# Reordered ends and start of two attention layers, and four single exps taken from the score bank in layer 1

## The chip, the cores and the metric

One core of a Trainium2 chip runs the whole program in one launch. The metric is the device time of the core in microseconds (us). Five engines work side by side, each through its own program in its own order: TensorE (PE: matrix products; PEld: its weight loads), VectorE (DVE), ScalarE (ACT), GpSimd (POOL) and SyncE (SP, which issues DMAs). They meet only at semaphores that the program sets and waits for.

## What is computed

Two layers of gated cross attention and a feed-forward block each, in fp32. `x` is 2 x 1024 x 256; the context has 77 keys; there are 16 heads of 16.

```
x = x + tanh(g_xattn[0]) * attention_0(layernorm(x), ctx, bias, causal mask)     # bias is 2 x 16 x 1024 x 77
x = x + tanh(g_ffn[0])   * experts(layernorm(x))     # 8 experts, each token goes to the one with the largest gate logit
x = x + tanh(g_xattn[1]) * attention_1(layernorm(x), ctx)                        # no bias, no mask
x = x + tanh(g_ffn[1])   * (layernorm(x) @ M + bias)  # a filter in the frequency domain, folded into one 256 x 256 matrix M
```

Attention is `softmax(q k / 4 + bias) v`, then an output product with `wo`. The softmax divides by the sum after the product with the values: the values' block carries a column of ones.

## The kernel before

**Tiles and units.** The 2048 tokens are 16 tiles of 128. A tile's attention has two units, an even one and an odd one, of 8 heads each; so a layer has 32 units. `attention_steps` (line 231) makes one step per unit on each engine, first written out, then as a loop, then written out for the last units and for eleven steps more, in which what is still in flight is finished. One step holds work of units and tiles of different age. The scores of unit u come first on TensorE. Its transposed weights come two steps later (`LAG_T`), the product with the values three steps later (`LAG_V`), and what follows the attention (a layernorm, its transposes, and the product with the gate weights in layer 0 or with `M` in layer 1) up to eleven steps later.

**TensorE's step** (line 504). Scores of the unit into both banks of `score_ps` (L517 in layer 1, L521 in layer 0). On even steps the transposes of a finished tile's attention output (L534) and the next tile's query product (L480). Transposes of the weights of two units ago (L547). On even steps the post product (L557, gate or `M`) and the output product (L565), both into `out_ps`. The product with the values of three units ago (L579). On odd steps the transpose of the normed residual (L591) and, last, the transpose of the next but one tile's normed input (L473).

**VectorE's step** (line 1161) in layer 1: on odd steps `lower` (L1154, the low halves of the queries), the residual (L1084) and the final sum (L1097); then the maximum over each of 8 heads (L1136), the subtraction of it from all scores, written to `s_sb` (L1145), statistics, and the division (L1109, L1119). On even steps the next input is summed (L985) and normed (L1015).

**ScalarE's step** (line 740) in layer 1: on even steps the copy of the transposed input (`keep_xT`, L707) and of the transposed output (L749); the exp of the unit before, one instruction over all 616 columns (L765); on even steps the query copies (L720, L721) and their partial copies (L727); the copy of the transposed weights to `pt_sb` (L707); on odd steps the copy of the transposed residual (L707). In layer 0 the exp is already split: four heads one by one with the maximum as a bias (L761), and one instruction over the other four, from which GpSimd has subtracted the maximum (L924). There VectorE has moved the scores out of the bank while adding the attention bias (L1132).

**The score banks** are free for the next unit when VectorE has read them: TensorE waits for `s_taken` ahead of L517 and L521.

**Start.** TensorE transposes the weights, the context and the small weights (L498, L500), projects keys and values (L435, L449) and the first tile's query. GpSimd adds the mask's penalty to the attention bias, two instructions a tile (`penalize`, L905), four ahead of its loop; SP loads the bias in halves of 1232 KB (L297). VectorE scales the rows of the output biases (L1066) ahead of its loop.

**Between the layers.** After layer 0 VectorE makes the routing (L1236 to L1301): counts per expert, the slot of each token, one-hot tables `hi_hot` and `lo_hot` (L1274 to L1280), from which TensorE finds the row of each slot (L631), and `tile_e`, the expert of each of 23 tiles (L1286 to L1289). SP waits for `tile_e` (semaphore `slots`) to load each tile's expert weights (L354). GpSimd gathers the tokens with an indirect DMA (L859). The experts (L663, L674) follow, and their results come back through memory (L865, L399).

The lines that the change touches: 489 to 596 (TensorE's start and step), 618 to 643 (routing, idle matmuls), 733 to 765 (ScalarE), 900 to 957 (GpSimd), 1057 to 1147 (VectorE's start, `leave`, `softmax`) and 1252 to 1289 (routing).

## Time and profile before

| | us |
|---|---|
| three runs | 532.78, 533.9, 536.87 (median 533.9) |
| the profiled execution | 537.13 |
| its span, first to last instruction | 535.3 |
| TensorE products busy | 482.4 (90%) |
| VectorE busy | 295.9 (55%) |
| ScalarE busy | 224.4 (42%) |
| GpSimd busy | 202.8 (38%) |

The profile is of one execution. A busy share is over the whole span, while each stage has its own limit: the expert loop alone keeps TensorE busy for 173 of 175 us and leaves VectorE at 41. Products are pipelined and their ends modelled, so that two neighbours can overlap in the rows. PEclk is TensorE's granted clock as a share of 2.4 GHz; 0.5 is 1.2 GHz.

### The profile page before, as it was taken

To read this page: it belongs to the slowest core of one execution; us is meant where nothing else is said; L and a number is where in the kernel's file an instruction comes from. 1 tells how busy PE (TensorE), PEld (TensorE's weight loads), DVE (VectorE), ACT (ScalarE), POOL (GpSimd) and SP (SyncE) were. 2 spreads that over 40 slices of the span, in tenths; PEclk is the share of its full clock that TensorE was granted. 3 is DMA by queue.
4 is the path that set the end of the run, shared out by engine and by line. 5 is a ranking of instruction groups with operands and counts; after the bars stand their busy time and mean duration, and the time that the engine had idled before them with its cause. 6 is when DMAs were issued, how large, how long until landed. Compare 5 with 4: busy or idle time off the path is not lost.

```text
span 535.3 us, 10847 instructions
## 1 busy us (share of the span) xinstructions
PE 482.4 (90%) x3281; PEld 429.6 (80%) x3282; DVE 295.9 (55%) x687; ACT 224.4 (42%) x613; POOL 202.8 (38%) x302
## 2 busy tenths in 40 slices
PE   2879999999986969999999999999599999999875
PEld 1757888888774859999999999998489888899763
DVE  0568988889743733421221222221689998898742
ACT  1248777767741103122221112210367666566430
POOL 4299777877411022322222222211322434243131
PEclk9999999999985779999999999999789999999996
DMA  7999605016062055665556556522200000000000
GB/s 189 276 314 312 210 21 169 20 47 218 20 209 70 1 206 194 202 209 185 180 201 212 204 209 195 185 82 81 97 1 1 11 21 10 20 11 21 21 20 31
DMA packets 50810, 65.35 MB, mean 122 GB/s; under 512 B 4926, under 2 KB 42298, under 8 KB 50778
## 3 DMA queue, kind: packets, MB, share of 16 engines
q1 hardware_dynamic: 44954, 56.09, 33.2%
q0 software_dynamic: 2416, 6.43, 3.4%
q10 hardware_dynamic: 3408, 2.44, 1.4%
q8 instruction: 17, 0.28, 0.2%
q14 instruction: 15, 0.12, 0.1%
HBM read 57.73 MB, written 7.21 MB: 121 GB/s over the span
## 4 chain that ended last, share of the span: by engine, by line
PE 73%; DVE 11%; DMA 5%; issue 4%; ACT 3%; SPq 2%; POOL 1%; DVEq 0%; ACTq 0%; POOLq 0%
PE o_ps L674 15%; PE o_ps L579 10%; PE score_ps L663 8%; PE pt_ps L663 7%; PE out_ps L565 5%; PE pt_ps L547 5%; PE in_ps L480 5%; PE out_ps L557 4%; PE score_ps L521 4%; DMA wide<-in_fside_Bx16xSxS_dram 2%; PE out_ps L534 2%; PE score_ps L517 2%; PE pt_ps L461 2%; DVE mx_sb L1136 2%; DMA xn_sb<-normed_x,row_u 1%
## 5 line engine op out<-in xcount | busy, mean ns | idle before, releaser
L674 PE MATMUL o_ps<-wide,hT 128*128 x368 | 83.3, 379 | 0.7 <-DVE ys_sb L1319 0.7
L579 PEld LDWEIGHTS o_ps<-vblk,pt_sb 124*128 124x128 f32 x640 | 80.0, 194 | 1.7
L579 PE MATMUL o_ps<-vblk,pt_sb 124*128 124x51 f32 x640 | 78.8, 270 | 0.0
L674 PEld LDWEIGHTS o_ps<-wide,hT 128*128 128x128 f32 x368 | 68.1, 190 | 9.4 <-issue 1.1
L707 ACT ACTIVATE pt_sb<-pt_ps 124x640 f32<-124x640 f32 x64 | 44.9, 701 | 32.8 <-PE pt_ps L547 32.4
L865 POOL DMA_INDIRECT expert_y<-ys_sb,row_u x23 | 23.2, 1010 | 82.3 <-DVE ys_sb L1319 82.3
L859 POOL DMA_INDIRECT xn_sb<-normed_x,row_u x23 | 22.3, 971 | 71.9 <-PE in_ps L649 52.6
L873 POOL TENSOR_TENSOR po_ve<-po_mv,power 128x1 f32<-128x1 f32 x32 | 7.0, 219 | 111.9 <-DVE po_mv L1203 111.9
L547 PE MATMUL pt_ps<-cst,s_sb 128*124 128x128 f32 x320 | 46.8, 278 | 1.2 <-ACT pt_sb L707 1.2
L663 PEld LDWEIGHTS score_ps<-xnT_sb,w_sb 128*128 128x128 f32 x384 | 46.7, 199 | 1.5 <-ACT xnT_sb L707 1.0
L663 PE MATMUL score_ps<-xnT_sb,w_sb 128*128 128x128 f32 x384 | 46.9, 283 | 0.6 <-ACT xnT_sb L707 0.6
L905 POOL TENSOR_TENSOR wide<-wide,rt_sb 128x616 f32<-128x616 f32 (+1 forms) x32 | 44.6, 1398 | 7.4 <-DMA wide<-in_fside_Bx16xSxS_dram 7.4
L547 PEld LDWEIGHTS pt_ps<-cst,s_sb 128*124 128x124 f32 x320 | 37.0, 141 | 8.0 <-ACT s_sb L765 5.6
L663 PEld LDWEIGHTS pt_ps<-xnT_sb,w_sb 128*128 128x128 f32 x352 | 41.0, 192 | 1.2 <-ACT xnT_sb L707 0.7
L663 PE MATMUL pt_ps<-xnT_sb,w_sb 128*128 128x128 f32 x352 | 41.2, 275 | 0.5 <-ACT xnT_sb L707 0.5
L480 PE MATMUL in_ps<-xnT_sb,wq_sb 128*128 128x128 f32 x256 | 37.7, 294 | 1.5 <-ACT xnT_sb L707 1.4
L707 ACT ACTIVATE xnT_sb<-in_ps 128x256 f32<-128x256 f32 x55 | 21.0, 383 | 42.4 <-PE in_ps L649 28.4
L765 ACT ACTIVATE s_sb<-s_sb 128x308 f32<-128x308 f32 (+1 forms) x64 | 37.5, 586 | 3.0 <-DVE s_sb L1145 1.8
L834 ACT ACTIVATE hT<-score_ps,b1T 128x128 f32<-128x128 f32 x48 | 13.7, 368 | 57.7 <-PE score_ps L663 57.7
L1311 DVE TENSOR_SCALAR hT<-score_ps,b1T 128x128 f32<-128x128 f32 x48 | 13.5, 345 | 44.0 <-PE score_ps L663 44.0
L480 PEld LDWEIGHTS in_ps<-xnT_sb,wq_sb 128*128 128x128 f32 x256 | 33.5, 204 | 4.7 <-ACT xnT_sb L707 4.3
L565 PE MATMUL out_ps<-wo_sb,oT_sb 128*128 128x256 f32 x128 | 36.8, 413 | 0.0
(166 smaller groups left out, 850.9 us busy)
## 6 DMA issues: line engine op xcount, KB each, us to landing
w_sb<-in_L_ffn_w_dram SPq DMA_DIRECT2D x23, 1024.0 KB, 5.0
wide<-in_fside_Bx16xSxS_dram SPq DMA_DIRECT2D x8, 1232.0 KB, 12.1
wide<-in_L_ffn_w_dram SPq DMA_DIRECT2D x8, 1024.0 KB, 7.1
w_sb<-expert_y SPq DMA_DIRECT2D x8, 256.0 KB, 4.5
out_dram<-x_sb SPq DMA_DIRECT2D x16, 128.0 KB, 1.9
b2t_sb<-in_L_ffn_b_dram SPq DMA_DIRECT2D x12, 128.0 KB, 2.9
b2s_sb<-in_L_ffn_b_dram SPq DMA_DIRECT2D x11, 128.0 KB, 2.9
x_sb<-in_x_dram SPq DMA_DIRECT2D x4, 256.0 KB, 9.0
```

Of the source, the lines that this page charges most:

```text
L480: t = nc.tensor.matmul(in_ps[:, oc * P:(oc + 1) * P], wq_sb[:, ic, oc * P:(oc + 1) * P], xnT_sb[:, ic, :], start=(ic == 0), stop=(ic == DC ...
L521: t = nc.tensor.matmul(score_ps[:, h, 0:QK], qT_sb[64 * h:64 * h + 64, b, c, :], kbd[64 * h:64 * h + 64, c, b, :, :].rearrange("p h k -> p ...
L547: t = nc.tensor.transpose(ptT(w), s_sb[:, k2, w * TW:(w + 1) * TW], ident)
L565: t = nc.tensor.matmul(out_ps[:, 0:D], oT_sb[:, b, ic, :], wo_sb[:, ic, :], start=(ic == 0), stop=(ic == DC - 1))
L579: t = nc.tensor.matmul(o_ps[:, b, at:at + WH * HV], pt_sb[0:TW, kv % 2, w * P:(w + 1) * P], vblk[0:TW, b, w, c, :, :].rearrange("p h e -> ...
L663: i = nc.tensor.matmul(h_ps[parity][:, f // 4, f % 4 * P:(f % 4 + 1) * P], w1_tile[parity][:, c, f * P:(f + 1) * P], xsT_sb[:, c, :], star ...
L674: i = nc.tensor.matmul(o_ps[:, 0, 0:D], hT_sb[parity][:, f, :], w2_sb[:, bass.ds(e * (FC * D) + f * D, D)], start=(f == 0), stop=(f == FC ...
L707: nc.scalar.activation(out_, in_, ACT.Copy).then_inc(s, 1)
L765: nc.scalar.activation(s_sb[:, kk, 0:n], s_sb[:, kk, 0:n], ACT.Exp).then_inc(s["exp_done"], 1)
L859: nc.gpsimd.indirect_dma_start(out=xs_sb[t % 2], out_offset=None, in_=xn_dram, in_offset=bass.IndirectOffsetOnAxis(row_u[:, 0, t:t + 1], 0 ...
L865: nc.gpsimd.indirect_dma_start(out=y_dram, out_offset=bass.IndirectOffsetOnAxis(row_u[:, 1, t:t + 1], 0), in_=y_sb[t % 2], in_offset=None) ...
L905: nc.gpsimd.tensor_tensor(v, v, pen[:, b, bass.ds(j, 1), :].to_broadcast([P, UH, KEYS]), ALU.add).then_inc(pen_done, 1)
```

## The change

Six things are changed; the rest of the diff is semaphores and the moving of code.

1. **Layer 1, softmax.** VectorE takes the maximum negated, and adds it to the four heads of the first score bank only. ScalarE takes exp of the four heads of the second bank one by one, straight from PSUM with the maximum as its bias, and then of the other four in one instruction. TensorE's next scores wait for VectorE (`s_taken`) and for ScalarE's four reads (`s_read`). The output copy `keep_oT` of layer 1 is moved behind the exps.
2. **The ends of both layers.** In the steps after the last unit the value product and the weights' transposes come ahead of the output transposes; the post product goes to `in_ps` and doesn't wait for the output copy; short idle matmuls (`keep_warm`, 128 columns) stand ahead of some waits.
3. **The start.** The small weights are turned ahead of the first query; the last two weight matrices and the values are prepared within the first three steps; the scaled rows are made in VectorE's second step; penalties run two units ahead of VectorE instead of four, and the first waits for half of the first bias load.
4. **Routing.** `tile_e` is made right after the counts; `hi_hot` is made by GpSimd.
5. **Idle matmuls** also ahead of the routing (8), as 20 of 128 columns instead of 10 of 256 ahead of layer 1, and in its first three steps (4, 2, 6).
6. VectorE scales the mask ahead of the first statistics.

```diff
@@ TensorE
+            def keep_warm(bank, n):
+                for i in range(n):
+                    nc.tensor.matmul(bank[:, 0:P], ident, ident, start=True, stop=True)
...
+                def post(j, k, tail):
+                    m = 2 * j + (k - LAG_POST - 1) // 2
+                    if tile_on(j, m):
+                        rhs, n = (gwT, NE) if l == 0 else (m_sb, D)
+                        pe.wait_ge(s["po_ev"], m + 1)
+                        if not tail and tile_on(j, 2 * j + k // 2 - 3):
+                            pe.wait_ge(s["oT_ev"], 2 * j + k // 2 - 2)
+                        for c in range(DC):
+                            t = nc.tensor.matmul(in_ps[:, 0:n] if tail else out_ps[:, D:D + n], po_xT[:, c, :], rhs[:, c, :],
+                                                 start=(c == 0), stop=(c == DC - 1))
+                        t.then_inc(s["po_done"], 1)
...
                 def step(j, k):
+                    tail = isinstance(j, int) and 4 * j + k >= UNITS
+                    late = isinstance(j, int) and 4 * j + k > UNITS + LAG_V
+                    if late:
+                        pe.wait_ge(s["s_taken"] if l == 0 else s_read, UNITS)
...
+                    if l == 1 and isinstance(j, int) and j == 0:
+                        keep_warm(out_ps, (4, 2, 6, 0)[k])
                     if unit_on(j, k):
...
                         wait(pe, s["s_taken"], 4 * j + k)
+                        if l == 1:
+                            wait(pe, s_read, 4 * j + k)
...
+                    if l == 0 and isinstance(j, int) and 4 * j + k == 0:
+                        turn_weights(2, 4)
+                    if l == 0 and isinstance(j, int) and 4 * j + k in (1, 2):
+                        pe.wait_ge(wT_ev, 3)
+                        prepare_values(0, 4 * j + k - 1)
+                    if tail:
+                        weigh(j, k)
+                        turn_weighted(j, k)
                     if k % 2 == 0:
...
+                            if late:
+                                keep_warm(score_ps[:, 0, :], 4)
                             pe.wait_ge(s["on_done"], m + 1)
...
+                    if not tail:
+                        turn_weighted(j, k)
...
+                    if not tail:
+                        weigh(j, k)
                     if k % 2 == 1:
...
+                            if late:
+                                keep_warm(score_ps[:, 0, :], 3)
                             pe.wait_ge(s["po_xn"], m + 1)
...
+            keep_warm(score_ps[:, 0, :], 8)
             pe.wait_ge(hots_made, 1)
@@ ScalarE, step
                         if tile_on(j, m):
                             keep_xT(m)
-                        m, b = 2 * j + k // 2 - 3, (k // 2 + 1) % 2
...
+                        if l == 0:
+                            keep_oT(j, k)
...
-                        act.wait_ge(s["maxed"] if l == 0 else s["s_taken"], 4 * j + k)
-                        for h in range(QH if l == 0 else UH, UH):
+                        act.wait_ge(s["maxed"], 4 * j + k)
+                        if l == 1:
+                            wait(act, s["pt_done"], 4 * j + k - 4)
+                        for h in range(QH, UH):
                             v = s_sb[:, kk, h * KEYS:(h + 1) * KEYS]
-                            nc.scalar.activation(v, v, ACT.Exp, bias=mx_sb[:, kk, h:h + 1])
-                        if l == 0:
-                            act.wait_ge(subbed, 4 * j + k)
-                        n = QK if l == 0 else UK
-                        nc.scalar.activation(s_sb[:, kk, 0:n], s_sb[:, kk, 0:n], ACT.Exp).then_inc(s["exp_done"], 1)
+                            raw_v = v if l == 0 else score_ps[:, 1, (h - QH) * KEYS:(h - QH + 1) * KEYS]
+                            i = nc.scalar.activation(v, raw_v, ACT.Exp, bias=mx_sb[:, kk, h:h + 1])
+                        if l == 1:
+                            i.then_inc(s_read, 1)
+                        act.wait_ge(subbed if l == 0 else s["s_taken"], 4 * j + k)
+                        nc.scalar.activation(s_sb[:, kk, 0:QK], s_sb[:, kk, 0:QK], ACT.Exp).then_inc(s["exp_done"], 1)
+                    if l == 1 and k % 2 == 0:
+                        keep_oT(j, k)
@@ GpSimd
-                pool.wait_ge(rows_ready, 3)
-                add_bo(0, 0, 0)
-                add_bo(0, 1, 1)
+                if l == 0:
+                    pool.wait_ge(pen_made, 1)
+                    for c in range(2):
+                        penalize(0, 0, c)
...
+            pool.wait_ge(one_made, 1)
+            nc.gpsimd.tensor_scalar(hi_hot[:, :, 1, :], one, cst[:, C_TOKEN:C_TOKEN + 1], None, ALU.mult
+                                    ).then_inc(high_made, 1)
+            nc.gpsimd.tensor_tensor(
+                hi_hot[:, :, 0, :], one, cst[:, C_TOKEN_TILE:C_TOKEN_TILE + NT].unsqueeze(2).to_broadcast([P, NT, MT]),
+                ALU.mult).then_inc(high_made, 1)
@@ VectorE, softmax of layer 1
-                        nc.vector.tensor_reduce(mq, pv, AX_X, ALU.max).then_inc(s["maxed"], 1)
+                        wait(dve, s["exp_done"], 4 * j + k - 3)
+                        nc.vector.tensor_reduce(mq, pv, AX_X, ALU.max, negate=True).then_inc(s["maxed"], 1)
...
-                            sv, pv, mq.unsqueeze(3).to_broadcast([P, 2, QH, KEYS]), ALU.subtract
+                            sv[:, 0], pv[:, 0], mq[:, 0].unsqueeze(2).to_broadcast([P, QH, KEYS]), ALU.add
                         ).then_inc(s["s_taken"], 1)
@@ VectorE, routing
             link(nc.vector.tensor_tensor_scan(ends, cst[:, C_ONE:C_ONE + NE], n_tiles, 0.0, ALU.mult, ALU.add))
+            cmp_ = rt[:, 9:11, :].rearrange("p i n -> p (i n)")[:, 0:MT * (NE - 1)].rearrange("p (t e) -> p t e", t=MT)
...
+            nc.vector.tensor_copy(tile_e[:, 0:MT], rt[:, 11, 0:MT]).then_inc(slots, 2)
```

## Rows read from the trace of the kernel before

**Rows 1.** Stages: us; busy us of PE, PEld, DVE, ACT, POOL; clock; DMA.

```profile
147.00:172.80 25.80, 20.04 (x103) 16.17 (x103) 9.16 (x28) 7.14 (x19) 3.62 (x9) 0.69 0.44 145
...
381.00:505.00 124.00, 115.62 (x842) 107.45 (x842) 107.97 (x231) 78.20 (x171) 39.66 (x75) 0.97 0.03 12
505.00:535.30 30.30, 20.44 (x108) 15.47 (x107) 12.21 (x28) 6.41 (x15) 6.45 (x13) 0.84 0.08 27
...
520.00:530.00 10.00, 6.16 (x18) 3.66 (x18) 3.96 (x10) 1.60 (x5) 3.58 (x7) 0.77 0.09 30
```

**Rows 2.** Timeline of layer 1, odd unit to next even unit: start, length, engine, line.

```profile
463.61 0.81 PE L517 MATMUL score_ps<-kparts_sb,qparts_sb 128*128 128x308 f32 x4
...
465.18 0.79 DVE L1136 TENSOR_REDUCE mx_sb<-score_ps 128x8 f32<-128x616 f32 x1
...
466.10 0.38 PE L473 MATMUL in_ps<-cst,xn_sb 128*128 128x128 f32 x2
...
466.65 0.38 ACT L707 ACTIVATE xnT_sb<-in_ps 128x256 f32<-128x256 f32 x1
...
466.95 0.83 PE L517 MATMUL score_ps<-kparts_sb,qparts_sb 128*128 128x308 f32 x4 [0.47 <-DVE s_sb L1145]
```

**Rows 3.** The same timeline, that even unit to its odd one.

```profile
468.13 0.44 PE L534 MATMUL out_ps<-cst,on_sb 128*128 128x128 f32 x2 [0.36 <-DVE on_sb L1119]
...
469.73 0.37 ACT L720 ACTIVATE qT_sb<-in_ps,cols 128x128 f32<-128x128 f32 x1
...
471.25 0.70 ACT L707 ACTIVATE pt_sb<-pt_ps 124x640 f32<-124x640 f32 x1
...
472.61 0.81 PE L517 MATMUL score_ps<-kparts_sb,qparts_sb 128*128 128x308 f32 x4
```

**Rows 4.** All maxima of layer 1 (ns least, median, most); four exps of layer 0.

```profile
L1136 DVE TENSOR_REDUCE mx_sb<-score_ps x32: 765/800/801, 382.5 to 505.8; 128x8 f32<-128x616 f32 x32
...
145.32 1.10 ACT L761 ACTIVATE s_sb<-s_sb,mx_sb 128x77 f32<-128x77 f32 x4
```

**Rows 5.** Timeline and chain of waits (start, length, what) around routing and experts.

```profile
177.46 0.17 DVE L1254 TENSOR_TENSOR_SCAN rt_sb<-cst,rt_sb 128x8 f32<-128x8 f32 x1
...
186.35 1.62 SPq L354 DMA_DIRECT2D w_sb<-in_L_ffn_w_dram  x2
...
188.26 7.32 DMA xn_sb<-normed_x,row_u
...
196.93 5.84 PE score_ps L663 x32
...
210.98 3.57 PE score_ps L663 x32
...
368.07 2.40 DMA expert_y<-ys_sb,row_u
```

**Rows 6.** Timeline of the two ends, TensorE and VectorE.

```profile
156.96 0.99 PE L557 MATMUL out_ps<-gwT,rows 128*128 128x8 f32 x4 [0.81 <-ACT oT_sb L749]
...
157.80 2.05 PE L565 MATMUL out_ps<-wo_sb,oT_sb 128*128 128x256 f32 x4
...
159.90 0.48 DVE L1084 SCALAR_TENSOR_TENSOR x_sb<-out_ps,tg,x_sb 128x256 f32<-128x256 f32 x1 [3.57 <-PE out_ps L565]
...
161.66 0.65 PE L591 MATMUL out_ps<-cst,b2s_sb 128*128 128x128 f32 x2
...
521.77 1.81 PE L557 MATMUL out_ps<-m_sb,rows 128*128 128x256 f32 x4 [0.81 <-ACT oT_sb L749]
```

**Rows 7.** The start: timeline, and a DMA issue with its time to landing.

```profile
12.67 5.37 SPq L297 DMA_DIRECT2D wide<-in_fside_Bx16xSxS_dram  x2
...
wide<-in_fside_Bx16xSxS_dram SPq DMA_DIRECT2D x1, 1232.0 KB, 9.7
...
26.39 5.43 POOL L905 TENSOR_TENSOR wide<-wide,rt_sb 128x616 f32<-128x616 f32 x4 [7.41 <-DMA wide<-in_fside_Bx16xSxS_dram]
...
31.96 0.80 DVE L1132 TENSOR_TENSOR s_sb<-score_ps,wide 128x616 f32<-128x616 f32 x1 [6.63 <-POOL s_sb L951]
```

More of the change, by code:

```diff
@@ L614, in _ @@
             project_keys(0)
+            pe.wait_ge(small_in, 16 * 4)
+            for c in range(DC):
+                nc.tensor.transpose(pt_ps[:, 1, c * NE:(c + 1) * NE], gw_raw[:, c * P:(c + 1) * P],
+                                    ident[0:NE, 0:NE])
+            nc.tensor.transpose(pt_ps[:, 1, DC * NE:DC * NE + NE * FC], b1_raw,
+                                ident[0:NE * FC, 0:NE * FC]).then_inc(sm_done, 1)
             attend(0)
+            keep_warm(score_ps[:, 0, :], 8)
             pe.wait_ge(hots_made, 1)
@@ L639, in _ @@
             pe.wait_ge(L[1]["kbd_ready"], QH)
-            def keep_warm(n):
-                for i in range(n):
-                    nc.tensor.matmul(out_ps[:, 0:D], ident, cst[:, C_ID:C_ID + D], start=True, stop=True)
             def turn_xs(t, parity):
@@ L728, in keep_q, with keep_oT @@
                         i.then_inc(q_high, 1)
+                def keep_oT(j, k):
+                    m, b = 2 * j + k // 2 - 3, (k // 2 + 1) % 2
+                    if tile_on(j, m):
+                        act.wait_ge(s["oT_done"], m + 1)
+                        for c in range(DC):
+                            i = nc.scalar.activation(oT_sb[:, b, c, :], out_ps[:, c * P:(c + 1) * P],
+                                                     ACT.Identity, bias=cols[:, 8 + 2 * l + c:9 + 2 * l + c])
+                        i.then_inc(s["oT_ev"], 1)
                 keep_xT(0)
@@ L929, in step @@
                             rstd_in(s, m, (k // 2 + 1) % 2)
+                    if isinstance(j, int) and 4 * j + k == 1:
+                        pool.wait_ge(rows_ready, 3)
+                        add_bo(0, 0, 0)
+                        add_bo(0, 1, 1)
                     if k % 2 == 1:
@@ L1097, in leave @@
                             nc.vector.scalar_tensor_tensor(
-                                out=xt, in0=out_ps[:, D:2 * D].unsqueeze(1), scalar=tg[:, 3:4], in1=xt,
+                                out=xt, in0=bank[:, at:at + D].unsqueeze(1), scalar=tg[:, 3:4], in1=xt,
                                 op0=ALU.mult, op1=ALU.add).then_inc(s["po_read"], 1)
```

202 lines of the change are left out of this document (90 added, 112 removed).

## The prediction

> **What bounds the kernel now.** I read the busy time by stage first, then the timeline of one tile of layer 1, then the chain of waits over the short stages between the long ones. Five stages matter. The expert loop in the middle is untouched. The steady part of layer 0 is limited by TensorE, and the change only moves work around it. That leaves the start, the end of layer 0, the routing that follows, the loop of layer 1, and the last end.
>
> In the loop of layer 1 TensorE is busy 115.6 of 124 us and VectorE 108.0, ScalarE only 78.2 [rows 1]. One tile is an even and an odd unit (8 heads each). TensorE goes from an odd unit's scores to the next even unit's in 3.34 us, the last 0.47 of it waiting for VectorE's subtraction [rows 2], and from the even to the odd one in 5.66 us, 0.36 of it waiting for VectorE's divided output [rows 2, 3]. Without those waits the legs would be 2.87 and 5.30. So two engines nearly tie, and ScalarE has slack on average. The question is whether it has slack at the right moment.
>
> **Layer 1, the step that decides.** Removed: half of VectorE's subtraction (0.80 us over 616 columns, so some 0.35 per unit) and half of ScalarE's joint exp. Added: four single exps out of the score bank, four taking 1.10 us in layer 0 where the same form stands [rows 4]; those read SBUF, the new ones PSUM. No row of before has 77 columns out of PSUM. The 0.38 us copy of 256 columns from PSUM [rows 2] bounds one from above, 1.5 for four; a quarter of 1.10 bounds it from below unless PSUM is read faster, 1.0 for four. I take 1.10, the row with the same size.
>
> The new wait is what costs. The score banks are used by every unit, so TensorE may now write the next scores only when ScalarE has read the old ones. Queued behind that wait on TensorE is all its work, since it runs in program order. And ScalarE's program for an even step begins with the copy of the next tile's transposed input, and only then comes to the exps of the odd unit. That transpose is TensorE's last work of the odd step. So the order is forced: transpose, copy, four exps, scores.
>
> Odd to even, counted from the odd scores at 463.61 [rows 2]: transpose issued at +2.49, ended +2.87; copy starts at +3.04; its successor can start some 0.3 later, +3.34; four exps 1.10, +4.44; hand-over 0.06: **+4.5**, where before it was 3.34 at worst. The maximum that the exps need took 0.80 and began 1.57 after the scores [rows 2], so it is no later than +2.4 and hidden.
>
> Even to odd, counted from the even scores at 466.95 [rows 2, 3]: the output transpose at +1.18, or +0.82 without its wait; ScalarE then has the query copies (1.60 after that transpose), two partial copies of them and the copy of the transposed weights (3.12 after it, 0.70 long), so the exps of the even unit can start at about +4.6 and end at +5.6: **+5.6**, against 5.30 of TensorE alone. Moving the output copy behind the exps lengthens neither leg; it fits in the slack before the query copies.
>
> A full tile is then 10.1 us. Before, the 32 maxima started from 382.5 to 505.8 [rows 4], 123.3 us for 31 units, 7.95 a tile. After: ten full tiles 101 us; the first four, which lack the copies of older tiles, about 37; the last one and a half, without new inputs, about 14. Together 152, or 29 more. Neighbouring instructions of ScalarE overlap by a little, so I take **+27**. Ends: 20, if each leg is 0.25 shorter; 32, if an exp out of PSUM costs 10% more and the legs stretch. VectorE's saving is worth nothing here, as VectorE no longer ends any wait.
>
> **Routing.** The table of experts per tile is made at the end of VectorE's chain, and SP's first weight load is issued at 186.35; the gather of tokens issued at 188.26 then lands only after 7.32 us, beside 2 MB of weights [rows 5]. After the change the table is made right behind the scan at 177.46, three short operations later, so SP's two loads go out some 7 us earlier and are over by then. An uncontended indirect transfer of the same size took 2.40 [rows 5]; I take 3, which saves 4.3. Then TensorE has no idle gap before the experts. In the gap it fell to the lower of its levels, and the first hidden product took 5.84 us against 3.57 later [rows 5]: 2.3 more, and 0.4 on the transposes. The two one-hot products that move to POOL (0.55 and 0.41 on VectorE) run beside the other one-hots, and TensorE is busy with other products until 186; if POOL were three times slower they would still be ready. Gain **7**, ends 4 (gather 5 us, clock as before) and 9.
>
> **End of layer 0.** From 147 to 172.8 TensorE is at a mean clock of 0.69 [rows 1]. The gate product goes to a bank of its own and no longer waits for the output copy: the output product started 0.84 us after it [rows 6], and this stands on the chain for two tiles, 1.7. The last weighting product goes ahead of the output transposes: the residual was done at 160.38, and the next transpose had to wait for TensorE until 161.66 [rows 6], 1.2. Against it: the weighting and transposes now stand before the output transposes of two earlier tiles, up to 1.6, most of which later waits absorb. Gain **3**, ends 1 and 5. The idle matmuls (4 ahead of an output transpose, 3 ahead of a normed one, 8 after the end) run where TensorE waits, at most 0.9 us each group, and hide under the wait for VectorE; without it they would cost that.
>
> The clock fell in this end while TensorE kept waiting for half a microsecond to a microsecond at a time (0.81 us ahead of the gate product in [rows 6]), so I keep the lower level. The Trainium skill ("TensorE: Matmul & The Clock Gate", Part 1) states that the engine starts throttled and that activity releases it. By that page the idle matmuls could hold the level: the output product at 1.11 instead of 2.05 and its neighbours likewise, some 3 us more over both ends, and the sum would be +10 instead of +13. I keep the row, since seven short matmuls fill little of 25 us.
>
> **The last end.** The same three edits; the product with the filter matrix took 1.81 us ahead of the last output product [rows 6], and the weighting product leaves the chain too. 505 to 535.3 had a clock of 0.84 [rows 1]. Gain **4**, ends 2 and 5.
>
> **Start.** The first bias half lands 9.7 us after 12.67, at 22.4, not both at 26.3; four penalties (5.43) ran before VectorE's first addition at 31.96 [rows 7]. After: half the bias and one penalty, so that addition could go at 24. But the values' products, the scaled rows (3 products and a reduction on VectorE, nearly 3 us) and two weight turns move between the first units on TensorE, VectorE, ScalarE and POOL; the small weights' turn now stands ahead of the first query on TensorE, behind DMAs that SP issued last. I count these as equal by the fifth unit. Gain **0**, ends 2 lost and 4 won. In steady layer 0 a penalty is now two units ahead instead of four, 7 us, which covers its 1.4. The idle matmuls at the start of layer 1 stand in the wait for the first queries: nothing, or 1 either way.
>
> **Sum.** 27 - 7 - 3 - 4 - 0 = +13. The profiled execution took 537.1 us (span 535.3 and 1.8 around it), near the slowest of the three runs; on it the sum gives 550, on the median of 533.9 it gives **547**.
>
> **Rivals.**
> 1. Gains and loss cancel: layer 1 loses 20 to 24 and the ends and routing give 19 to 24, so 529 to 539. For: every gain has an upper end that a warm clock would reach. Against: all must come together. 0.17.
> 2. Faster: the odd-to-even leg stays at 3.3 us or less, because the exps get through before the copy matters, and VectorE's relief brings the tile to TensorE's 8.2 or just under. Then layer 1 gives 0 to 5, and the whole is 515 to 520. It decides at 3.3 us on that leg. For: ScalarE is idle 37% of layer 1. Against: the transpose and the copy of rows 2 stand ahead of the exps in program order, and 2.87 + 0.17 is already spent when the copy starts. 0.15.
> 3. The clock falls inside layer 1. TensorE would be busy about 8 of 10.1 us. At 62% busy, from 520 to 530, the mean clock was 0.77 [rows 1]. If a third of fourteen tiles ran their 8 us of products at half rate, some 4 to 5 us each beyond the wait, that is 20 more: 565 to 570. 0.05.
>
> **How the numbers follow.** My forecast, layer 1 lengthened and the gains as summed, spans 539 to 557 and has 0.63. With rival 1 the range 531 to 557 holds about 0.78. Faster by over 1% (about what a measurement of this kernel can tell from no change) is rival 2 and a little of rival 1: 0.16. Within 1% is most of rival 1 and the lowest of the forecast: 0.18. Slower: 0.66.
>
> **What would show it.** Layer 1's maxima should spread over about 150 us instead of 123, TensorE's scores waiting for ScalarE's exp, about 1.6 us behind each input transpose. The first gather should land in about 3 us and TensorE start the experts without a gap. From the last scores to the end should be 24 us instead of 28. If the scores still wait for VectorE, or layer 1's tile stays near 8 us, the forecast is wrong in its main term; if the routing is no shorter, in the second.

## The result, and the profile after

The changed kernel took 553.1 us (median of 4 runs, 550.0 to 560.6) beside 533.3 for the kernel before: 1.034 times as long, 95% interval 1.024 to 1.044. The ratio leaves out the run of 560.6, counted as slow because it is over 1.5% above the fastest; it is the run that was profiled. Timed again as c1_again, it took 560.9 (560.0 to 562.9): 1.051, interval 1.043 to 1.060. The forecast was 547, range 531 to 557; the first median lies in it, the second 4 us above. Why the same kernel has two medians is part of the answer.

The profiled execution has a span of 558.4, 23.1 us of span more than the one of before. I divided both at the same marks: layer 0's first and last bias addition, the first routing operation, layer 1's first and last maximum.

| stage | before | after | forecast of the difference |
|---|---|---|---|
| start and loop of layer 0, to the last addition | 147.0 | 144.8 | 0 |
| end of layer 0 | 25.8 | 28.7 | -3 |
| routing and experts | 209.7 | 201.5 | -7 |
| loop of layer 1, 31 units | 123.4 | 158.9 | +27 |
| last end | 29.4 | 24.5 | -4 |

By windows, with the columns of [rows 1], the end of layer 0, the loop of layer 1 and the last end look like this in after:

```profile
144.80:173.50 28.70, 25.22 (x125) 22.11 (x125) 9.04 (x27) 7.01 (x19) 3.62 (x9) 0.63 0.41 131
376.00:532.00 156.00, 125.75 (x832) 117.92 (x833) 95.75 (x225) 97.81 (x294) 39.18 (x77) 0.89 0.03 9
533.90:558.00 24.10, 18.36 (x123) 15.31 (x120) 11.87 (x28) 6.89 (x19) 6.43 (x13) 1.00 0.10 34
```

Beside [rows 1], the loop has TensorE 126 of 156 us busy where it had 116 of 124; ScalarE's busy time went up by 20 and VectorE's down by 12, and neither is full. The clock is 0.89 where it was 0.97. The end of layer 0 has a lower clock than before (0.63 against 0.69), the last end a full one.

One tile of layer 1 in the timeline answers [rows 2, 3]; first from the odd unit's scores to the next even ones, then on to the odd ones:

```profile
463.01 0.80 PE L566 MATMUL score_ps<-kparts_sb,qparts_sb 128*128 128x308 f32 x4 [0.16 <-ACT s_sb L805]
...
463.94 0.80 DVE L1198 TENSOR_REDUCE mx_sb<-score_ps 128x8 f32<-128x616 f32 x1 [1.00 <-PE score_ps L566]
...
465.25 0.40 PE L622 MATMUL out_ps<-cst,b2t_sb 128*128 128x128 f32 x2
...
465.48 0.38 PE L480 MATMUL in_ps<-cst,xn_sb 128*128 128x128 f32 x2
...
465.76 0.38 ACT L743 ACTIVATE rows<-out_ps 128x256 f32<-128x256 f32 x1 [0.58 <-PE out_ps L622]
...
466.04 0.38 ACT L743 ACTIVATE xnT_sb<-in_ps 128x256 f32<-128x256 f32 x1
466.30 0.97 ACT L805 ACTIVATE s_sb<-score_ps,mx_sb 128x77 f32<-128x77 f32 x4
...
467.42 0.80 PE L566 MATMUL score_ps<-kparts_sb,qparts_sb 128*128 128x308 f32 x4 [1.56 <-ACT s_sb L805]
...
470.97 0.70 ACT L743 ACTIVATE pt_sb<-pt_ps 124x640 f32<-124x640 f32 x1
...
471.44 1.22 PE L526 MATMUL o_ps<-vblk,pt_sb 124*128 124x51 f32 x10
471.70 0.97 ACT L805 ACTIVATE s_sb<-score_ps,mx_sb 128x77 f32<-128x77 f32 x4
...
472.82 0.67 PE L566 MATMUL score_ps<-kparts_sb,qparts_sb 128*128 128x308 f32 x3 [0.16 <-ACT s_sb L805]
```

The maximum is done by 464.8, but the exps that need it start at 466.30. ScalarE copies `pt_sb` till 465.17, then waits 0.58 us for TensorE's two transposes, 465.25 and 465.48, and copies them, because those copies stand ahead of the exps in its program. TensorE then waits 1.56 us. Over the loop, this is one row of the costliest groups:

```profile
L566 PE MATMUL score_ps<-kparts_sb,qparts_sb 128*128 128x308 f32 x128 | 29.0, 354 | 30.8 <-ACT s_sb L805 30.0 <-DVE qparts_sb L1216 0.4
```

30.0 us of waiting ahead of the scores, put down to ScalarE's exps. The Trainium skill ("Perfetto Trace Analysis", section "Matmuls") says that independent groups of matmuls should rotate through different PSUM banks, so that emptying one overlaps the next. The trace fits it: here every unit uses the same score banks, and the time to empty them, one subtraction of 0.80 us behind the maximum before, now runs through ScalarE's queue. No run here rotates the banks.

Routing, answering [rows 5]:

```profile
180.62 1.63 SPq L356 DMA_DIRECT2D w_sb<-in_L_ffn_w_dram  x2
...
182.90 2.78 DVE L1345 TENSOR_TENSOR lo_hot<-cst,rt_sb 128x512 bf16<-128x512 f32 x4
...
183.08 2.10 POOL L1009 TENSOR_SCALAR hi_hot<-rt_sb,cst 128x368 bf16<-128x368 f32 x1 [14.43 <-DVE rt_sb L1341]
...
185.17 1.18 POOL L1011 TENSOR_TENSOR hi_hot<-rt_sb,cst 128x368 bf16<-128x368 f32 x1
...
186.41 0.57 PE L671 MATMUL o_ps<-hi_hot,lo_hot 128*128 128x46 bf16 x16 [1.18 <-POOL hi_hot L1011]
...
188.21 1.10 POOL L905 DMA_INDIRECT xn_sb<-normed_x,row_u  x1 [1.86 <-DVE row_u L1358]
...
191.21 0.41 PE L685 MATMUL in_ps<-cst,xn_sb 128*128 128x128 f32 x2
...
192.17 3.84 PE L699 MATMUL score_ps<-xnT_sb,w_sb 128*128 128x128 f32 x32 [0.55 <-ACT xnT_sb L743]
```

Counted from the first routing operation, the weights are issued 6.5 us earlier; the gather is in use 3.0 us after its issue, where it landed after 7.32, and the first hidden product takes 3.84, not 5.84. But the two products on POOL take 2.10 and 1.18, and TensorE waits 1.18 for the second.

The end of layer 0, answering [rows 6], with the idle matmuls (L418):

```profile
151.18 1.60 PE L526 MATMUL o_ps<-vblk,pt_sb 124*128 124x51 f32 x10 [0.80 <-ACT pt_sb L743]
...
161.12 0.48 DVE L1176 SCALAR_TENSOR_TENSOR on_sb<-o_ps,no_key,rs_sb 128x256 f32<-128x256 f32 x1
...
161.42 1.91 PE L418 MATMUL score_ps<-cst 128*128 128x128 f32 x8
...
163.13 0.63 PE L593 MATMUL out_ps<-cst,on_sb 128*128 128x128 f32 x2
```

TensorE waits 0.80 for ScalarE ahead of the value product that was moved up, and the clock falls during that product, at 152.1, 7.2 us behind the last addition, where before it fell 9.8 behind it. At 1.2 GHz the eight passes of four idle matmuls take 1.91 us, and the output transpose behind them, whose input was written by 161.6, starts at 163.13.

### The profile page after: what moved, and what is told of

It is laid out like the page before. It is cut to its first block, busy times and chain, and to the rows that moved or that the text cites. A ratio compares the mean times of both kernels' runs of the same rounds, so it can differ in the third digit from the quotient of the medians.

```text
span 558.4 us, 11244 instructions
## 1 busy us (share of the span) xinstructions
PE 497.0 (89%) x3381; PEld 447.9 (80%) x3382; DVE 285.7 (51%) x685; ACT 244.0 (44%) x741; POOL 204.6 (37%) x304
## 4 chain that ended last, share of the span: by engine, by line
PE 78%; ACT 10%; issue 6%; DMA 3%; DVE 1%; POOL 1%; ACTq 0%; SPq 0%; POOLq 0%; DVEq 0%
PE o_ps L710 14%; PE o_ps L526 11%; PE score_ps L699 8%; PE pt_ps L699 7%; PE in_ps L487 7%; PE pt_ps L510 7%; PE score_ps L566 5%; PE out_ps L608 4%; ACT s_sb L805 4%; PE score_ps L570 4%; DMA w_sb<-in_L_xattn_wq_dram 2%; PE out_ps L541 2%; PE out_ps L593 2%; ACT pt_sb L743 2%; PE out_ps L622 1%
## 5 line engine op out<-in xcount | busy, mean ns | idle before, releaser
L526 PE MATMUL o_ps<-vblk,pt_sb 124*128 124x51 f32 x640 | 81.1, 275 | 1.7 <-ACT pt_sb L743 1.7
L566 PE MATMUL score_ps<-kparts_sb,qparts_sb 128*128 128x308 f32 x128 | 29.0, 354 | 30.8 <-ACT s_sb L805 30.0
L510 PE MATMUL pt_ps<-cst,s_sb 128*124 128x128 f32 x320 | 49.5, 289 | 0.2 <-ACT pt_sb L743 0.2
L566 PEld LDWEIGHTS score_ps<-kparts_sb,qparts_sb 128*128 128x128 f32 x128 | 20.8, 209 | 35.9 <-issue 35.3
L699 PEld LDWEIGHTS score_ps<-xnT_sb,w_sb 128*128 128x128 f32 x384 | 44.7, 192 | 1.4 <-ACT xnT_sb L743 0.8
L699 PE MATMUL score_ps<-xnT_sb,w_sb 128*128 128x128 f32 x384 | 44.9, 275 | 0.6 <-ACT xnT_sb L743 0.6
L510 PEld LDWEIGHTS pt_ps<-cst,s_sb 128*124 128x124 f32 x320 | 40.1, 150 | 6.5 <-ACT s_sb L809 4.6
L1198 DVE TENSOR_REDUCE mx_sb<-score_ps 128x8 f32<-128x616 f32 x32 | 25.6, 799 | 34.7 <-PE score_ps L566 18.1
L487 PE MATMUL in_ps<-xnT_sb,wq_sb 128*128 128x128 f32 x256 | 40.8, 311 | 2.6 <-ACT xnT_sb L743 2.6
L487 PEld LDWEIGHTS in_ps<-xnT_sb,wq_sb 128*128 128x128 f32 x256 | 37.1, 222 | 5.1 <-ACT xnT_sb L743 4.8
L743 ACT ACTIVATE xnT_sb<-in_ps 128x256 f32<-128x256 f32 x55 | 21.1, 383 | 44.0 <-PE in_ps L685 24.8
```

Of the source, the lines that this page charges most:

```text
L487: t = nc.tensor.matmul(in_ps[:, oc * P:(oc + 1) * P], wq_sb[:, ic, oc * P:(oc + 1) * P], xnT_sb[:, ic, :], start=(ic == 0), stop=(ic == DC ...
L510: t = nc.tensor.transpose(ptT(w), s_sb[:, k2, w * TW:(w + 1) * TW], ident)
L526: t = nc.tensor.matmul(o_ps[:, b, at:at + WH * HV], pt_sb[0:TW, kv % 2, w * P:(w + 1) * P], vblk[0:TW, b, w, c, :, :].rearrange("p h e -> ...
L566: t = nc.tensor.matmul(score_ps[:, h, 0:QK], qparts[:, b, 2 * c + h, :], kparts[:, part, 2 * c + h, b, :], start=(part == 0), stop=(part = ...
L699: i = nc.tensor.matmul(h_ps[parity][:, f // 4, f % 4 * P:(f % 4 + 1) * P], w1_tile[parity][:, c, f * P:(f + 1) * P], xsT_sb[:, c, :], star ...
L743: nc.scalar.activation(out_, in_, ACT.Copy).then_inc(s, 1)
```

## The experiments

The times of one profile each, divided as above (us); "legs" are the medians of tiles 6 to 12 from even to odd and from odd to even scores, by their first weight load; "rise" is when TensorE's clock went up to stay, by the clock records of the trace. These begin with the first rise, and PEclk and the mean clocks count the time ahead of it as full, although equal products take twice as long there (last section).

| kernel | median, ratio to before (95%) | rise | last addition | end of layer 0 | routing, experts | loop, layer 1 | legs | last end |
|---|---|---|---|---|---|---|---|---|
| before | 533 to 534 | 27.1 | 147.0 | 25.8 | 209.7 | 123.4 | 5.64, 2.63 | 29.4 |
| c1_again | 560.9, 1.051 (1.043 to 1.060) | 25.2 | 144.3 | 28.7 | 201.8 | 158.5 | 5.40, 4.42 | 24.5 |
| c2_softmax_undone | 523.2, 0.976 (0.968 to 0.985) | 37.0 | 149.2 | 28.7 | 201.7 | 121.3 | 5.64, 2.63 | 24.8 |
| c3_softmax_alone | 575.3, 1.077 (1.068 to 1.085) | 30.0 | 147.3 | 22.1 | 209.2 | 162.9 | 5.41, 4.41 | 31.2 |
| c4_exps_first | 548.6, 1.025 (1.017 to 1.034) | 30.8 | 146.5 | 27.1 | 200.8 | 151.1 | 5.41, 4.14 | 24.5 |
| c5_odd_exps_in_step | 535.2, 1.004 (1.000 to 1.008) | 40.8 | 151.1 | 26.1 | 201.3 | 132.7 | 5.41, 3.10 | 24.5 |
| c6_both_exps_in_step | 536.6, 1.003 (0.999 to 1.007) | 31.7 | 147.0 | 28.4 | 201.9 | 132.9 | 5.09, 3.77 | 24.5 |
| c7_no_idle_in_ends | 524.9, 0.983 (0.976 to 0.990) | 41.0 | 151.3 | 26.0 | 202.2 | 121.3 | | 27.2 |
| c8_hi_hot_vector | 523.5, 0.976 (0.966 to 0.987) | 33.6 | 147.7 | 26.1 | 201.8 | 121.3 | | 24.8 |
| c9_idle_at_start | 520.0, 0.975 (0.969 to 0.980) | 27.7 | 145.1 | 26.2 | 202.5 | 121.4 | | 24.8 |
| c10_idle_in_tail | 519.3, 0.973 (0.967 to 0.979) | 31.5 | 146.7 | 21.2 | 201.4 | 122.7 | | 25.8 |
| c11_loop_clock_held | 552.2, 1.033 (1.028 to 1.039) | 31.3 | 146.8 | 28.6 | 201.8 | 147.7 | 5.40, 4.36 | 24.5 |
| c12_ends_and_start_held | 515.6, 0.964 (0.961 to 0.968) | 26.6 | 144.6 | 21.2 | 201.0 | 121.4 | | 25.2 |

### Which part costs: c1, c2, c3

c1_again is the changed kernel itself, no edit.

> The changed kernel once more, to see its layer-1 loop beside the kernel before on one chip. Theory (the order on the shared score bank, transpose of x, ScalarE's copy, four exps, next scores, lengthens each tile): 550, the 31 unit steps of layer 1 take 123.3 + 25 to 30, with the leg from an odd to an even unit at 4.3 to 4.5 us in stretches at 2.4 GHz too. Rival (the loss is the lowered clock of the first profile, where seven stretches of layer 1 stood at 1.2 GHz): in a profile with fewer such stretches the loop comes to under 123.3 + 15 and the leg to under 3.8.

The loop came to 158.5 with the clock low for some 30 us of it, so this run could not part the two; c11 does.

c2_softmax_undone:

```diff
-                            raw_v = v if l == 0 else score_ps[:, 1, (h - QH) * KEYS:(h - QH + 1) * KEYS]
-                            i = nc.scalar.activation(v, raw_v, ACT.Exp, bias=mx_sb[:, kk, h:h + 1])
...
+                        n = QK if l == 0 else UK
+                        nc.scalar.activation(s_sb[:, kk, 0:n], s_sb[:, kk, 0:n], ACT.Exp).then_inc(s["exp_done"], 1)
...
-                            sv[:, 0], pv[:, 0], mq[:, 0].unsqueeze(2).to_broadcast([P, QH, KEYS]), ALU.add
+                            sv, pv, mq.unsqueeze(3).to_broadcast([P, 2, QH, KEYS]), ALU.subtract
```

> The changed kernel with layer 1's softmax as before (VectorE subtracts all eight maxima, one exp of 616 columns, the score bank freed by VectorE alone); start, ends, idle matmuls and routing stay changed. Theory (only the softmax costs): the sum of the other parts as the first profile of the changed kernel shows them, start -2, end of layer 0 +3, routing -7.5, last end -5, so 521 to 524 and layer 1's loop within 2 us of 123.3. Rival (the rest of the change, its idle matmuls and moved queues, is what slows the loop): the loop stays over 135 and the time over 535.

523.2, loop 121.3: the softmax is the whole loss, and the rest of the change is a gain of some 10 us (8 to 17 by the interval). The window of the loop:

```profile
381.00:500.00 119.00, 111.89 (x842) 103.79 (x842) 105.54 (x227) 77.38 (x169) 41.84 (x77) 1.00 0.04 12
```

TensorE is busy 112 of 119 us and the clock is 1.00 throughout.

c3_softmax_alone is the same edit the other way round, in the kernel before.

> The kernel before with layer 1's softmax alone changed. Theory: the whole loss shows without the rest, 533 + 25 to 30, so 558 to 563. Rival (the loss needs the new ends or the idle matmuls ahead of layer 1): within 5 us of 533 to 540.

575.3, more than the theory: legs as in the full change, loop +39.5, and the clock 0.86 over it. The theory had no term for the clock; how much of the excess is the clock's, no run shows.

### Where in ScalarE's order: c4, c5, c6

c4_exps_first moves the copy of the transposed x behind the four exps:

```diff
-                    if k % 2 == 0:
+                    if k % 2 == 0 and l == 0:
                         m = 2 * j + k // 2 + 1
                         if tile_on(j, m):
                             keep_xT(m)
...
                             i.then_inc(s_read, 1)
+                    if l == 1 and k % 2 == 0 and tile_on(j, 2 * j + k // 2 + 1):
+                        keep_xT(2 * j + k // 2 + 1)
```

> The changed kernel, but on ScalarE's even steps of layer 1 the four exps that free the score bank stand ahead of the copy of the transposed x instead of behind it; no instruction is added or taken away. Theory (it is the place behind that copy that costs): the exps start about 1.4 us sooner, the odd-to-even leg falls from 4.4 to about 3.0 to 3.3, 15 to 16 such legs give 17 to 22 us, so 528 to 534. Rival (ScalarE's five exps a unit are simply too much work, or the one-bank chain scores, max, exps is as long anyway): the leg stays over 4.0, the even-to-odd leg takes back what is gained, and the time stays over 543.

The theory missed: 548.6, leg 4.14, only 0.28 shorter. That is what the rival forecast, but its reason doesn't hold, as c5 shows. The timeline of the leg says why:

```profile
465.45 0.40 PE L622 MATMUL out_ps<-cst,b2s_sb 128*128 128x128 f32 x2
...
465.89 0.38 ACT L743 ACTIVATE rows<-out_ps 128x256 f32<-128x256 f32 x1 [0.58 <-PE out_ps L622]
...
466.36 0.97 ACT L804 ACTIVATE s_sb<-score_ps,mx_sb 128x77 f32<-128x77 f32 x4
...
467.21 0.40 ACT L743 ACTIVATE xnT_sb<-in_ps 128x256 f32<-128x256 f32 x1
...
467.48 1.16 PE L566 MATMUL score_ps<-kparts_sb,qparts_sb 128*128 128x308 f32 x4 [1.41 <-ACT s_sb L804]
```

The exps pass the x copy (467.21), but another copy stands ahead of them, that of the normed output's transpose (465.89, called rows here), and TensorE issues that transpose (465.45) only 0.24 us ahead of the one of x.

c5_odd_exps_in_step puts the odd unit's exps ahead of that one too:

```diff
                         kk = (k - 1) % 4
+                        if l == 0 or k % 2 == 1:
+                            free_scores(j, k - 1, kk)
...
+                    if l == 1 and k % 2 == 1 and unit_on(j, k):
+                        free_scores(j, k, k)
                     if k % 2 == 1:
                         m = 2 * j + (k - LAG_POST) // 2
```

Here free_scores is the wait for the maximum and the four exps, as they were.

> The changed kernel, with the four exps of each odd unit of layer 1 moved further ahead on ScalarE than in the run before this one: into the odd step itself, right behind the copy pt_sb and ahead of both copies of transposes (po_xT, xT); the even units' exps stay. Theory A (ScalarE takes its work in order, and any copy that waits for a transpose of TensorE and stands ahead of the exps holds the bank; with only the xT copy passed, po_xT took its place): scores start as soon as TensorE has done its own transposes, the odd-to-even leg falls from 4.1 to about 3.3, the loop from 151 to 133 to 140, the time to 530 to 538. Theory B (max and exps of one bank take that long wherever they stand): leg still over 3.9, loop within 4 us of 151.

Theory A: leg 3.10, loop 132.7 and time 535.2, which ties with the kernel before.

The same leg in its timeline:

```profile
470.23 0.70 ACT L743 ACTIVATE pt_sb<-pt_ps 124x640 f32<-124x640 f32 x1 [1.26 <-PE pt_ps L510]
...
470.83 0.96 ACT L794 ACTIVATE s_sb<-score_ps,mx_sb 128x77 f32<-128x77 f32 x4
...
471.00 0.40 PE L622 MATMUL out_ps<-cst,b2t_sb 128*128 128x128 f32 x2
...
471.65 0.41 ACT L743 ACTIVATE rows<-out_ps 128x256 f32<-128x256 f32 x1
...
471.94 0.80 PE L566 MATMUL score_ps<-kparts_sb,qparts_sb 128*128 128x308 f32 x4 [0.32 <-ACT s_sb L794]
```

The exps now run from 470.83 beside TensorE's own transposes, and the scores wait 0.32 instead of 1.56. No instruction was added or taken away: 26 us of loop hang on the place of four instructions, part of them through the clock, which fell twice in this loop and seven times in after's.

c6_both_exps_in_step moves the even unit's exps as well, behind keep_oT in their own step.

```diff
                         keep_oT(j, k)
+                        if unit_on(j, k):
+                            free_scores(j, k, k)
```

> As the run before, and the even units' four exps also in their own step, right behind the oT copies and ahead of q and pt_sb. Theory A with TensorE as the bound of the even step (its row shows 0.16 us of waiting in 5.4): under 5 us off the time of the run before, which comes from the first and last tiles. Rival (the even leg too waits for ScalarE's queue): the even-to-odd leg falls from 5.3 to under 4.6, 10 to 15 us less than the run before.

The time stays: even to odd 5.09 instead of 5.41, odd to even 3.77 instead of 3.10.

The timeline of one tile:

```profile
463.87 0.80 DVE L1207 TENSOR_REDUCE mx_sb<-score_ps 128x8 f32<-128x616 f32 x1 [0.23 <-DVE in_st L1055]
...
464.78 0.97 ACT L794 ACTIVATE s_sb<-score_ps,mx_sb 128x77 f32<-128x77 f32 x4 [2.12 <-DVE mx_sb L1207]
...
467.17 0.70 ACT L743 ACTIVATE pt_sb<-pt_ps 124x640 f32<-124x640 f32 x1
...
468.01 0.73 PE L510 MATMUL pt_ps<-cst,s_sb 128*124 128x128 f32 x5 [1.16 <-ACT pt_sb L743]
```

ScalarE waits 2.12 us for VectorE's maximum, its q copies and pt_sb come that much later, and TensorE's transposes of the odd step wait 1.16 for pt_sb. The first five tiles won 4 us, the middle gave them back. With the loop at 132.7 against 121.3, some 11 us of the new softmax stay lost in both orders; c5 loses 10 of them in the first five tiles, where both falls of its clock lie (10.2 us at 1.2 GHz), c6 spread out. That no order does better isn't shown.

### Order or clock: c11

```diff
+                            if c == 0 and tile_on(j, 2 * j + b - 2):
+                                wait(pe, s["pt_ev"], 4 * j + k - 2)
+                                keep_warm(pt_ps[:, 1, P:2 * P], 5)
                             wait(pe, s_read, 4 * j + k)
```

> The changed kernel with its new softmax, and five more idle matmuls (about 1.3 us at 2.4 GHz) at the even units of layer 1 from the third tile on, in the 1.56 us for which TensorE waits for ScalarE's exps of the odd unit; order and work of the other engines stay. It parts the two causes of the loop's 35 us. Theory (order is most of it, the lowered clock the smaller part): the falls inside layer 1 go away or shrink to one, the legs stay at 4.4 and 5.3, the loop goes from 158.5 to 149 to 153, the time to 551 to 556. Rival 1 (the lowered clock is most of it): the loop goes under 140 and the time under 543. Rival 2 (the idle matmuls don't hold the clock, or stand in the way): loop 157 or more, time 559 or more.

The loop's window (clock 0.98), and in the timeline the idle matmuls with the scores behind them:

```profile
378.00:524.00 146.00, 131.49 (x982) 124.88 (x983) 97.16 (x227) 97.74 (x294) 39.19 (x77) 0.98 0.03 10
```

```profile
459.74 1.28 PE L418 MATMUL pt_ps<-cst 128*128 128x128 f32 x10
461.37 0.83 PE L569 MATMUL score_ps<-kparts_sb,qparts_sb 128*128 128x308 f32 x4 [0.35 <-ACT s_sb L808]
```

Theory: time 552.2 and legs as without them; the loop, 147.7, came out 1.3 under its range. Of c1's 158.5, the lowered clock was 10.8 us and the order, against c2's 121.3, 26.4. Two falls (6.8 us in all) remained, so the clock's share is a lower bound by a little.

### The ends, the routing and the start: c7 to c10, c12

All four, and c12, start from c2. c7_no_idle_in_ends takes out the idle matmuls of both ends and ahead of the routing:

```diff
-                            if late:
-                                keep_warm(score_ps[:, 0, :], 4)
...
-                            if late:
-                                keep_warm(score_ps[:, 0, :], 3)
...
-            keep_warm(score_ps[:, 0, :], 8)
```

> The changed kernel with layer 1's softmax as before and without the idle matmuls of both ends and ahead of the routing (3, 4 and 8 at a time); those ahead of layer 1 stay. Theory (they stand in front of ready transposes at 1.2 GHz and cost more than they bring): the end of layer 0, 28.7 with them, comes to 26 to 27, the last end stays within 1 us of 24.8, time 520 to 523. Rival (they bring the clock back, so that the routing and the last end go faster): the clock returns later than 3 us behind the last logit, routing and end lose 2 to 5 us, time 525 to 529.

The end of layer 0 came to 26.0, as the theory had it, but the same code with the idle matmuls also gave 26.1 in two other profiles, so what they cost there isn't settled. In the last end the theory missed: without them the clock fell, and a product that takes 1.10 in after took twice as long, and that end 2.4 us more. The time, 524.9, lies above the theory's 520 to 523.

That product in the timeline of c7:

```profile
518.82 2.04 PE L541 MATMUL in_ps<-m_sb,rows 128*128 128x256 f32 x4 [0.57 <-ACT rows L736]
```

c8_hi_hot_vector moves the two products of the routing back to VectorE:

```diff
-            nc.gpsimd.tensor_scalar(hi_hot[:, :, 1, :], one, cst[:, C_TOKEN:C_TOKEN + 1], None, ALU.mult
...
+            nc.vector.tensor_scalar(hi_hot[:, :, 1, :], one, cst[:, C_TOKEN:C_TOKEN + 1], None, ALU.mult
```

> The changed kernel with layer 1's softmax as before and the two hi_hot products of the routing back on VectorE, between the comparison and lo_hot. Theory (on GpSimd they took 3.3 us beside VectorE's lo_hot and TensorE waited 1.2 us for them; on VectorE they push lo_hot back by their own 1.5 to 2): first gather within 0.7 us of where it is with GpSimd, time 522 to 524. Rival 1 (the two engines slow each other so much that VectorE alone is quicker): first gather 1 us or more earlier. Rival 2 (VectorE is the bound of the routing): 1 us or more later.

VectorE in the timeline of c8, the two products and lo_hot:

```profile
183.58 0.41 DVE L1330 TENSOR_SCALAR hi_hot<-rt_sb,cst 128x368 bf16<-128x368 f32 x1
183.91 0.54 DVE L1332 TENSOR_TENSOR hi_hot<-rt_sb,cst 128x368 bf16<-128x368 f32 x1
...
184.36 2.49 DVE L1336 TENSOR_TENSOR lo_hot<-cst,rt_sb 128x512 bf16<-128x512 f32 x4
```

They take 0.41 and 0.54 there, lo_hot starts 0.9 later behind them and takes 2.49 instead of 2.78, and the gather goes out 14.6 us behind the first routing operation in c8 as in after, 14.7: theory, the two places are worth the same.

c9_idle_at_start fills TensorE's waits in the first 27 us, for example:

```diff
             pe.wait_ge(cst_in, 16)
-            turn_weights(0, 2)
+            keep_warm(o_ps[:, 0, :], 6)
+            turn_weights(0, 1)
+            keep_warm(o_ps[:, 0, :], 2)
+            turn_weights(1, 2)
...
+                        keep_warm(out_ps, 2)
```

> The changed kernel with layer 1's softmax as before, and 15 more idle matmuls of 128 columns in the first 27 us, where TensorE waits for weights and copies. In the profiles so far with this layer-0 code the clock first rose at 24.1 to 41.0 us, and the last add of layer 0's loop came at 144.3 to 151.3, the later the later the clock rose, though the matmuls before it were the same. Theory (TensorE's few waits at the start decide whether the clock rises early, and that is worth up to 7 us): the clock is up by 26, the last add at 143.5 to 145.5, the time 517 to 521. Rival (the moment is not set by what TensorE does in its waits; the bias loads set the loop's pace): clock and last add scatter as before, 521 to 527, or up to 1 us more for matmuls in the way.

520.0; the clock rose at 27.7, not by 26, and the last addition came at 145.1. (The earliest rise without the idle matmuls was 25.2, not the 24.1 of the expectation.) That is at the good end of the ten profiles without them, but after and c1 got there too, so one profile leaves it likely and not shown. c12 had 26.6 and 144.6.

c10_idle_in_tail adds idle matmuls earlier in the tail, and moves TensorE's wait for the free score bank, into which they write, ahead of them:

```diff
                     if tail:
+                        if not late:
+                            keep_warm(score_ps[:, 0, :], (0, 5, 2, 3)[k])
                         weigh(j, k)
```

> The changed kernel with layer 1's softmax as before, and ten more idle matmuls in the three steps behind the last scores of each layer (5, 2 and 3), ahead of where the changed kernel begins with them and while the clock is still 2.4 GHz. Theory A (in layer 0 the idle matmuls come too late, when the clock has already fallen at 7 to 9 us behind the last add; earlier ones hold it): no fall between the last add and the routing, the end of layer 0 28.7 to 20 to 23 us, the first routing matmuls at 2.4 GHz, time 512 to 517. Theory B (the waits on other engines leave too much idle time, whatever fills some of it): the fall comes within 10 us of the last add as before and the added matmuls cost 0.5 to 3 us, 522 to 527.

TensorE in the timeline of c10, behind the last scores of layer 0:

```profile
152.10 1.28 PE L418 MATMUL score_ps<-cst 128*128 128x128 f32 x10
153.21 1.22 PE L526 MATMUL o_ps<-vblk,pt_sb 124*128 124x51 f32 x10
...
160.13 1.06 PE L418 MATMUL score_ps<-cst 128*128 128x128 f32 x8
...
162.12 1.13 PE L608 MATMUL out_ps<-wo_sb,oT_sb 128*128 128x256 f32 x4 [0.37 <-ACT oT_sb L772]
```

Theory A in its step: no fall from 31.5 to 366 us, the end of layer 0 is 21.2, 7.5 less than in c2, and eight passes of idle matmul take 1.06, not 1.91. The time, 519.3, is 2 us over the forecast, which took the 7 off c2's median of 523.2; the profiled execution of c2, from which the 28.7 is, took 527.6. Layer 1 gave some back: its loop took 1.4 us more than in c2 and the last end 1.0.

c12_ends_and_start_held joins c9 and c10, so it too has layer 1's softmax as before; the tail's matmuls stand in layer 0 alone (`not late and l == 0`).

> The changed kernel with layer 1's softmax as before, the idle matmuls of the first 27 us and, in layer 0 alone, those of the tail: the two additions that helped, together. Theory (the two gains lie in different stages and add): the clock rises by 28 us, no fall in the end of layer 0, that end at 21 to 22, the last end at 24.8 as without tail matmuls in layer 1, time 514 to 518. Rival (they do not add: the loop of layer 0 is set by its loads, so that an earlier start of the clock brings nothing): 518 to 521.

515.6 (513.7 to 516.5): faster than the kernel before by 3.2 to 3.9%. The last end, 25.2, is 0.4 over the theory's 24.8. The slices of its page, TensorE's clock, show one dip, in the start, from 19.8 to 26.6 us; ahead of it the clock had first risen at 13.0:

```profile
PEclk9799999999999999999999999999999999999999
```

## Why the prediction was right in its sign, point by point

- **Layer 1, the order.** Right in size, and in its place but for one copy (next point). Forecast: odd to even 4.5, even to odd 5.6, a tile 10.1; measured 4.41 and 5.40 in the tile shown, 9.8. With the clock nearly held (c11), the first four tiles took 37 us as forecast, the middle ones 9.7, the loop 147.7, which is 24 over before, inside 20 to 32. The single exps took 0.97 for four, under my 1.10 from SBUF. The Trainium skill ("Perfetto Trace Analysis", section "Optimizing Scalar/DVE Operations") gives ScalarE a lower access overhead on PSUM than on SBUF, and these two rows agree.
- **The step as I told it named one copy of two.** "Transpose, copy, four exps, scores" is so, but the copy of the normed output stands there as well; the undoing that my wording implies, c4, gave 0.28 us on the leg, and only c5 gave the rest.
- **Layer 1, the clock: the step that failed.** I gave rival 3 a chance of 0.05 and left nothing for it in the sum. It came in part: seven stretches at 1.2 GHz in after's loop, six in c1's, which by c11 cost 10.8 us in c1. I had worked out the long wait of each tile and had a stretch in which the clock fell [rows 1], but priced the wait as lost time alone. The number of falls differs between runs: the two fastest runs of the first timing, 550.0, had a mean clock of 0.975 and 0.981 over the span, near c11's 0.972; c1's had 0.951 to 0.957. That fits the two medians; what sets the number of falls stays open. So it is in part luck that the first median lies in the range: it rests on two runs with a clock near c11's, and on the start, the routing and the last end, which gave 4 us more than forecast and made up for most of the 6 that the end of layer 0 missed.
- **Routing.** Right: 7 forecast, 8.1 measured, and 7.2 to 8.9 in every profile with the new order. One sentence fell: POOL took 3.4 times VectorE's time and was not ready, and TensorE waited 1.18. It cost nothing on balance (c8).
- **End of layer 0: failed.** 3 gained was forecast, 2.9 were lost. With the clock fallen, the new order brings nothing that the runs show: without idle matmuls (c7) it took 26.0 against 25.8 in the old one, with the clock falling at about the same point behind the last addition. What counts there is when the clock falls: the old order, with a late fall (15.8 us behind the last addition), took 22.1 in c3. In ten profiles of the new order without earlier idle matmuls the fall came 7.2 to 9.2 us behind it; before and c3, with one code up to there, differ by 6, so whether the new order itself brings the fall forward stays open. The idle matmuls were priced at 0.9 us a group at most, hidden under waits; at 1.2 GHz the groups of after took 1.5 to 1.9, and the first stood ahead of a ready transpose. "Seven short matmuls fill little of 25 us" (they are ten: 4, 3 and 3) held for where the change puts them. The rule that I set against it (the Trainium skill, "TensorE: Matmul & The Clock Gate", Part 1: activity releases the throttle) fits c10, where ten more, put earlier, kept 2.4 GHz.
- **The last end.** 4 forecast, 5.0 measured, but not by the edits alone: here the clock stayed up, and by c7 2.4 of the 5 are the idle matmuls', which I had counted at nothing.
- **Start.** 0 forecast. The first addition came 7.4 us earlier, the last one 2.2; over nine more profiles of the same start (all but c3, c9, c12) it came between 144.3 and 151.3, median 147.0, as before: no gain in the middle, and 2.7 gained to 4.3 lost at the ends, where I gave 4 and 2.
- **The rivals.** The gains came to 12 us in the profile shown, where rival 1 needed 19 to 24. Rival 2 needed the leg at 3.3; it takes c5's order to reach that, and then the kernel ties with before.

## What to carry to other kernels

When work that empties a shared PSUM bank moves to another engine, read that engine's program order, not its busy share: every instruction ahead of it that waits for TensorE becomes part of TensorE's own loop, and all such instructions must be passed, not one. A wait that is put into a loop of TensorE can cost twice, once as waiting (26.4 us here) and once through the clock (10.8). In this kernel idle matmuls paid most where the clock was still high and the waits were about to begin; behind the fall they ran at half speed in front of ready work.

## What the runs showed of the hardware that I had not expected

The clock's first rise is not fixed by the program. PEclk counts the time ahead of it as full, but the length of equal products shows it. The second query product in the timeline of c1:

```profile
26.87 1.16 PE L487 MATMUL in_ps<-xnT_sb,wq_sb 128*128 128x128 f32 x8 [1.24 <-ACT xnT_sb L743]
```

and in that of c2, which has the same instructions to that point and comes 0.44 us later:

```profile
27.31 2.08 PE L487 MATMUL in_ps<-xnT_sb,wq_sb 128*128 128x128 f32 x8 [1.24 <-ACT xnT_sb L741]
```

In c1 the clock rose at 25.2, in c2 at 37.0, in c7 at 41.0, and each microsecond of delay went with about 0.4 us at the last addition (144.3, 149.2 and 151.3); the other profiles of this start lie between, on the same line. It may be part of why runs of one kernel lie several us apart; what sets the moment stays open.

GpSimd took 2.10 us for 368 columns that VectorE does in 0.41, while VectorE ran lo_hot. The Trainium skill ("SBUF — State Buffer", section "SBUF: two separate sides") says that a GpSimd operation that reads SBUF and a VectorE one with two SBUF inputs lock each other out for a whole instruction. The rows fit that in part: of the four lo_hot operations one took 0.98 us beside GpSimd's, the others 0.68, as all four do in c8; but VectorE was not held for the whole 2.10. No run here has the GpSimd products alone.
